# Five waits of GpSimd on VectorE's row bias, before the low half of the inputs of units 6 to 10

### What is the reference?

```
for l in range(3):
    scores = leaky_relu(x @ a_l[:d] (rows) + x @ a_l[d:] (columns) + attn_b[l], 0.2)
    attn   = softmax(where(mask, scores, -inf))
    h      = layernorm(x + attn @ x) * g1[l] + beta1[l]
    ff     = gelu(h @ W1[l] + b1[l]) @ W2[l] + b2[l]
    x      = layernorm(h + ff) * g2[l] + beta2[l]
out = layernorm(x_in + x)
```

### What was edited?

Ahead of five calls of `x_low` in GpSimd's list a wait for `s_cb` is put in: `x_low(w)` then starts only when `row_bias(w + 2)` of VectorE is done. Nothing is moved, and no arithmetic changes. The same wait, for unit u + 5 ahead of `x_low(u + 3)`, stands in the loop already.

```diff
             rstd(1, 2)
+            pool.wait_ge(s_cb, 9)
             x_low(6)
...
             rstd(1, 3)
+            pool.wait_ge(s_cb, 10)
             x_low(7)
...
             rstd(0, 7)
+            pool.wait_ge(s_cb, 11)
             x_low(8)
...
             split_w2_low(2)
+            pool.wait_ge(s_cb, 12)
             x_low(9)
...
             rstd(0, 9)
+            pool.wait_ge(s_cb, 13)
             x_low(10)
```

### What did one profiled run look like?

One profiled execution on the slowest core, in us unless ns is written; L12 is line 12 of the kernel. 1 busy time (PEld: TensorE's weight loads), 2 busy tenths in 40 slices (PEclk: granted clock), 3 DMA queues, 4 the chain that ended last, 5 costly groups with the idle time before them and its releaser, 6 DMA issues.

```text
span 1213.2 us, 25136 instructions
## 1 busy us (share of the span) xinstructions
PE 1176.3 (97%) x8353; PEld 830.9 (68%) x8353; DVE 1012.9 (83%) x3326; ACT 1018.6 (84%) x1846; POOL 858.4 (71%) x882
## 2 busy tenths in 40 slices
PE   5999999999999999999999999999999999999994
PEld 4776666667767676777777767777676777677663
DVE  7799998998977888788878878887888888887755
ACT  4799987788888888888888888888999999999663
POOL 1646585887676666657666766676788989987876
PEclk9799999999999999999999999999999999999998
DMA  8976354244322223233222223323343444444421
GB/s 252 235 184 157 75 130 114 62 113 88 60 62 55 54 62 54 53 54 62 54 52 54 62 59 52 60 59 65 76 97 88 105 105 96 88 108 100 108 60 63
DMA packets 248749, 107.16 MB, mean 88 GB/s; under 512 B 204936, under 2 KB 240812, under 8 KB 248620
## 3 DMA queue, kind: packets, MB, share of 16 engines
q1 hardware_dynamic: 248620, 105.57, 39.4%
HBM read 42.62 MB, written 12.58 MB: 45 GB/s over the span
## 4 chain that ended last, share of the span: by engine, by line
PE 88%; DVE 5%; issue 2%; ACT 2%; POOL 2%; DMA 1%; SPq 0%; ACTq 0%; DVEq 0%; POOLq 0%
PE f_bank L490 38%; PE f_bank L502 37%; PE xb L477 10%; PE s_bank L463 2%; DVE junk L1079 1%; POOL x_store L1574 1%; PE xb L517 1%; DVE x_store L1192 1%; DVE mask L1090 1%; DVE g_lo L1181 1%; DMA stage<-in_adj 1%; DVE bs L1160 0%; ACT e L751 0%; ACT g_hi L793 0%; DMA pt_lo<-p_lo 0%
## 5 line engine op out<-in xcount | busy, mean ns | idle before, releaser
L502 PE MATMUL f_bank<-w_hi,g_hi 128*128 128x256 bf16 x1532 | 417.6, 273 | 0.5
L502 PE MATMUL f_bank<-w_hi,g_lo 128*128 128x256 bf16 x1532 | 417.6, 273 | 0.0
L502 PE MATMUL f_bank<-w_lo,g_hi 128*128 128x256 bf16 x1532 | 417.6, 273 | 0.0
L1181 DVE TENSOR_TENSOR g_lo<-f_bank,g_hi 128x512 bf16<-128x512 f32 x384 | 261.3, 681 | 86.6 <-ACT g_hi L793 86.0
L785 ACT ACTIVATE f_bank<-f_bank,cols 128x512 f32<-128x512 f32 x384 | 252.5, 657 | 95.2 <-PE f_bank L490 94.4
L490 PE MATMUL f_bank<-nt_hi,w_hi 128*128 128x512 f16 x768 | 291.8, 380 | 5.8 <-DVE g_lo L1181 4.1
L490 PE MATMUL f_bank<-nt_lo,w_hi 128*128 128x512 f16 x768 | 291.6, 380 | 0.0
L490 PE MATMUL f_bank<-nt_hi,w_lo 128*128 128x512 f16 x768 | 291.6, 380 | 0.0
L793 ACT ACTIVATE g_hi<-f_bank 128x512 bf16<-128x512 f32 x384 | 226.7, 593 | 55.0 <-PE f_bank L502 52.3
L1574 POOL TENSOR_TENSOR x_store<-x_store,g_row 128x512 f32<-128x512 f32 x94 | 155.1, 1671 | 124.7 <-DVE x_store L1192 124.7
L502 PEld LDWEIGHTS f_bank<-w_hi,g_hi 128*128 128x128 bf16 x1532 | 149.8, 98 | 55.5 <-issue 2.7
(11 more groups left out here) (85 smaller groups left out, 2032.3 us busy)
## 6 DMA issues: line engine op xcount, KB each, us to landing
x_store<-in_x SPq DMA_DIRECT2D x16, 512.0 KB, 4.6
stage<-in_adj SPq DMA_DIRECT2D x16, 512.0 KB, 5.0
mask<-mask_store SPq DMA_DIRECT2D x32, 256.0 KB, 2.9
stage<-in_x SPq DMA_DIRECT2D x16, 512.0 KB, 3.9
out<-stage SPq DMA_DIRECT2D x15, 512.0 KB, 3.2
x_store<-in_L_gnn_W SPq DMA_DIRECT2D x6, 1024.0 KB, 7.2
mask_store<-mask SPq DMA_DIRECT2D x16, 256.0 KB, 2.9
pt_hi<-p_hi SPq DMA_TRANSPOSE x48, 3.0
```

Source lines behind the costliest of these rows:

```text
L502: mm = pe.matmul(f2_bank[:, t, :], a[q % 3][:, t * P:(t + 1) * P], b[:, l, c, :], start=(c == 0 and i == 0 and t % 2 == 0), stop=(c == FC ...
L1181: dve.tensor_tensor(g_lo[q % 3][:], f1_bank[q % NB1][:], g_hi[q % 3][:], ALU.subtract)\
```

### How fast was the old version?

| what | before |
|---|---|
| time, median of 3 runs | 1213.88 us (1213.3 to 1214.42) |
| time of the profiled execution, its span | 1215.14 us, 1213.2 us |
| busy: TensorE, VectorE, ScalarE, GpSimd | 1176.3, 1012.9, 1018.6, 858.4 us |
| VectorE's product with the attention row (L1079), 384 times | 437 ns mean |
| first feed-forward product (L490), one matmul of 512 columns | 380 ns mean |
| TensorE's waits for `g_lo`, 138 to 285 us | 4.1 us in 5 waits, the longest 2.4 us |
| TensorE busy, 275 to 400 us | 125.0 of 125.0 us |
| granted TensorE clock, 147 to 168, 168 to 178, 178 to 192 us | 1.00, 0.90, 0.95 |

### Did it help?

The kernel needs nearly the same time, 0.48% less.

The changed kernel takes 1208.4 us (median of 5 runs, 1207.29 to 1208.68) against 1213.88 us before: 5.5 us less, a ratio of 0.9952 with a 95% interval of 0.9938 to 0.9967. The profiled execution took 1207.59 us, its span is 1205.9 us.

A forecast was written before the change was run, and what follows sets the result against it. TensorE was taken to bound the kernel. Three stalls of 3.6 us and 1.6 us of slow matmuls made 5.2; less a little, 5 us gained gave 1208.9 us, range 1206.3 to 1211.8.

The forecast's parts named there:

- The main cause: Units 6 to 8: GpSimd's low halves stretch VectorE's instructions beside them, so g_lo comes late and TensorE waits three times.
- VectorE's gain of 8.3 us: At units 6, 7 and 8 VectorE reaches gl 1.9, 4.5 and 1.9 us earlier, 8.3 us in all.
- Only TensorE's own losses count: On the path, TensorE's three stalls and the slow matmuls count, 5.2 us together, not VectorE's 8.3 us.
- 1.6 us of slow matmuls behind the long one: After the 2.41 us stall, ten TensorE matmuls run slower at 1.2 GHz, about 1.6 us together.
- The size: Whole kernel: 5.2 us of TensorE losses less a little, 5 us gained, 1208.9 us.
- the stalls, put at 3.6 us: TensorE's three waits for VectorE's g_lo, 0.55, 2.41 and 0.65 us, 3.6 us together.
- The little that was taken off: A small deduction for GpSimd's later steps meeting VectorE's next subtractions, leaving 5 us of the 5.2.
- the moved low halves would stretch nothing, and end 1.4 us early: Delayed low halves meet only PSUM-reading subtractions; unit 7's ends at about 173.3 us, its aggregation due at about 174.7.
- The waits of units 9 and 10 do nothing: These waits are met already: row bias at 218.3 and 249.1 us, low halves at 224.95 and 250.7.

### Why was the prediction right?

- **The main cause, forecast and shown.** GpSimd's low halves of units 6, 7 and 8 (`x_lo = x - x_hi`, the steps that the new waits delay) ran beside VectorE's instructions that read SBUF, and the two held each other up; VectorE's next `g_lo` came late, and TensorE, the engine that bounds the kernel, stalled. With the low halves of these three units replaced by small operations, and no wait added, the kernel took 1208.41 us against 1213.87 before and 1208.4 with the waits; four scalings of VectorE that had taken 4.88 us took 1.37. With the waits kept and copies of the low halves put back at their old places it took 1212.18 us, and the same scalings 3.05 us; in the kernel before, the held-up scalings also met GpSimd's next addition, from 171.45 us on. The Trainium skill, page SBUF — State Buffer, section Who interferes with whom, says that a VectorE instruction with two SBUF inputs contends with a GpSimd instruction that reads SBUF, and that `tensor_scalar` can contend as well, in the modes that use both SBUF ports. VectorE's products with the attention row, which have two inputs and took 1.38 us instead of 0.41, agree with it. The scalings (`tensor_scalar`) were held up too, but no run here shows that they were in such a mode: undisturbed, the four took 1.37 us, hardly less than four products of the same size (140.70 to 142.15 us after the change).
- **VectorE's gain of 8.3 us: right.** Its busy time fell by 9.0 us in the whole kernel, 4.5 of them in the four scalings and the row bias behind them.
- **Only TensorE's own losses count: right.** The forecast took the stalls of 0.55, 2.41 and 0.65 us and 1.6 us of slow matmuls behind the long one, not VectorE's 8.3 us. The waits for `g_lo` from 138 to 285 us fell from 4.1 to 0.5 us. The granted clock from 168 to 180 us rose from 0.86 to 1.00, so the stretch at 1.2 GHz (clock 0.50 from 176 to 179 us) is gone. With the wait of unit 7 alone the long stall was wholly gone and both short ones stayed: 1210.49 us, or 3.4 us gained, and 4.2 in its trace (from GpSimd's last step ahead of the low half of unit 6 to TensorE's scores just after 290 us). With the waits of units 6 and 8 alone a stall of 2.80 us and the slow matmuls stayed: 1212.39 us, or 1.5 us gained, and 1.1 in its trace between the same places. The two add up to 4.9 us of the 5.5, and to 5.4 of the 5.7 that the trace of the whole change gained there.
- **The size: slightly small.** 5.2 us of losses less a little, 5 us, was forecast, and 5.5 measured (5.7 between those two places of the two traces). The term was the stalls, put at 3.6 us by the idle times that the timeline lists. Matmuls of 256 columns are listed with 0.27 us each but start 0.11 us apart, so by estimate each stall costs about 0.16 us more than its idle time, 0.5 us for three: at the first one the starts lie at 145.63 and 146.46 us, 0.72 us further apart than usual, where 0.55 us of idle time is listed. The little that was taken off, for GpSimd's later steps meeting VectorE's subtractions, did not show as a loss of TensorE.
- **A step that missed: that the moved low halves would stretch nothing, and end 1.4 us early.** The forecast had the low halves meet only subtractions that read PSUM. At unit 7 the low half met a split of the weights on VectorE that reads SBUF: it took 3.25 us instead of 2.27, the split 1.80 instead of 1.27 (it had taken 1.76 before, beside GpSimd's other steps). The low half ended at 171.70 us, the aggregation started at 172.29: 0.6 us to spare, not 1.4. TensorE did not wait for it. In the kernel with the copies put back this margin was used up, and TensorE waited 1.4 us for the low half.
- **The waits of units 9 and 10 do nothing: right.** No idle time of GpSimd ends with the row bias there.

### What carries over to other kernels?

When an instruction of one form takes several times its usual length, look at what the neighbour engine runs in the same microseconds; the engine counts as busy and the profile's busy share hides the wait. A wait that delays work with slack can make a kernel faster if it keeps that work away from a neighbour on the critical path. Price such a change by the bottleneck's own stalls at that place and by the clock behind them, not by the time that the neighbour saves, and check how much slack the delayed work has left.

### What did the runs show of the hardware?

- The two engines wait for each other, and here neither was spared: beside VectorE's split of the weights a low half of GpSimd took 3.25 us instead of 2.27, and the split 1.80 instead of 1.27.
- Even a tiny VectorE instruction is held up: in the kernel before, the row bias of 128x4 elements took 1.22 us beside GpSimd's additions of 128x512; after the change, with GpSimd idle beside it, 0.22.
- The length of GpSimd's instruction is not what counts. With two powers of 128x4 in the place of the low half, which read SBUF as well and took 1.00 and 1.07 us, VectorE's scalings beside them stayed at 1.37 us. In the kernel before, four products with two SBUF inputs took 0.39 to 0.42 us each from 165.64 us on, beside a power of 1.25 us that began at 165.66 us. The same page of the Trainium skill, SBUF — State Buffer, section Who interferes with whom, lets the one that comes first keep the shared ports for the whole instruction; beside these small operands the traces show no such block.
- TensorE's clock fell to 1.2 GHz behind idle stretches of 2.41 and 2.80 us (granted clock 0.86 from 168 to 180 us in both traces). It stayed at 2.4 GHz behind one of 1.35 us, the wait for the low half with the copies put back (1.00 from 174 to 186 us), and behind those of 0.55 to 0.68 us.
